# Wfc moved ahead of the attention, with the attention product on f16 halves

### Which function is being tuned?

```python
def _conv1x1_relu(x, w, b):
    y = jnp.einsum('oc,bchw->bohw', w, x) + b[None, :, None, None]
    return jax.nn.relu(y)
# rep = group norm of x (32 groups of 4 channels); x is (16, 128, 256, 64) f32
q = _conv1x1_relu(rep, wq, bq).transpose(0, 3, 2, 1)
k = _conv1x1_relu(rep, wk, bk).transpose(0, 3, 2, 1)
v = _conv1x1_relu(rep, wv, bv).transpose(0, 3, 2, 1)
attn = jnp.einsum('bwhc,bwgc->bwhg', q, k) / jnp.sqrt(C)
attn = jax.nn.softmax(attn, axis=-1)
out = jnp.einsum('bwhg,bwgc->bwhc', attn, v)
return x + _conv1x1_relu(out.transpose(0, 3, 2, 1), wfc, bfc)
```

### Which lines change?

Wfc is applied to v (fv = Wfc v, in f32, as one f32 matmul for each 128 tokens) ahead of the attention, since it commutes with the sum over tokens; bfc is added to fv, and what comes out of the attention product is the conv's result before its ReLU. fv and the transposed probabilities are split into f16 halves, and the attention product becomes three f16 products. The step that made o_hi, o_lo and Wfc on them is gone, and the ReLU and the sum with x are one VectorE instruction. 1/std of the group norm goes into the weights of q, k and v, once for each sample; x_hi and x_lo are then x less its mean. v is made like q and k (512 tokens at once) and transposed by the fv product. q, k and v are made two pairs ahead and have two buffers of halves. Both scalings of the probabilities are on GpSimd, x_lo is on VectorE, q_hi is on VectorE, fv_hi on ScalarE and fv_lo on GpSimd.

The new steps, of TensorE, ScalarE, GpSimd and VectorE in this order:

```diff
+            def step(i, par, buf, p, s):
                 nxt = 1 - par
                 if live(i):
...
+                    wait(pe, q_lo_done, i + 1)
                     wait(pe, k_lo_done, i + 1)
...
                     for w in range(PAIR):
                         wait(pe, exp_done[w], i)
                         for a in range(HALVES):
                             rows = slice(a * 128, (a + 1) * 128)
                             last = product(s_ps[w][:, a * H:(a + 1) * H],
...
+                                           [(q_hi[par][:, rows, w], k_hi[par][:, :, w]),
+                                            (q_hi[par][:, rows, w], k_lo[par][:, :, w]),
+                                            (q_lo[par][:, rows, w], k_hi[par][:, :, w])])
                         last.then_inc(s_in_psum[w], 1)
...
                 if live(i - 1):
...
                     for w in range(PAIR):
                         wait(pe, probs_done[w], i)
+                        wait(pe, pT_lo_done[w], i - 1)
                         for a in range(HALVES):
                             for b in range(HALVES):
                                 last = nc.tensor.transpose(t_ps[w][:, b * H + a * 128:b * H + (a + 1) * 128],
                                                            probs[nxt][w][:, a, b * 128:(b + 1) * 128], ident[:, :])
                         last.then_inc(t_in_psum[w], 1)
...
+                if live(i + 1):
+                    wait(pe, v32_done, i + 2)
+                    for t in range(PAIR * HALVES):
+                        w, tok = t // HALVES, slice(t % HALVES * 128, (t % HALVES + 1) * 128)
+                        last = nc.tensor.matmul(vf_ps[:, t * C:(t + 1) * C], v32[:, tok, w], wT[:, 3, :],
+                                                start=True, stop=True)
+                    last.then_inc(fv_in_psum, 1)
+                if live(i + 2):
+                    ahead = isinstance(p, int) and p + 2 >= PAIRS
+                    wb = 1 - buf if ahead else buf
+                    if isinstance(p, int) and p + 2 in (0, PAIRS):
+                        wait(pe, w_split_done, s + 2 if ahead else 1)
+                    wait(pe, x_lo_done, i + 3)
+                    for m, psum, evacuated, ready in ((0, q_hw, q32_done, q_in_psum), (1, k_hw, k32_done, k_in_psum),
+                                                      (2, v_hw, fv_done, v_in_psum)):
+                        wait(pe, evacuated, i + 2)
+                        product(psum, [(w_hi[wb][:, m, :], x_hi[par][:, :, :]), (w_lo[wb][:, m, :], x_hi[par][:, :, :]),
+                                       (w_hi[wb][:, m, :], x_lo[par][:, :, :])]).then_inc(ready, 1)
                 if live(i - 1):
...
+                    wait(pe, fv_lo_done, i)
+                    wait(pe, res_done, i - 1)
+                    for w in range(PAIR):
+                        wait(pe, pT_lo_done[w], i)
+                        last = product(u_ps[:, w * H:(w + 1) * H],
+                                       [pair for b in range(HALVES) for pair in
+                                        ((fv_hi[nxt][:, w * HALVES + b, :], pT_hi[w][:, b, :]),
+                                         (fv_lo[nxt][:, w * HALVES + b, :], pT_hi[w][:, b, :]),
+                                         (fv_hi[nxt][:, w * HALVES + b, :], pT_lo[w][:, b, :]))])
+                    last.then_inc(u_in_psum, 1)
...
+            def softmax_exp(i, par, w):
+                wait(act, max_done[w], i + 1)
+                wait(act, t_in_psum[w], i - 1)
                 for a in range(HALVES):
                     last = nc.scalar.activation(probs[par][w][:, a, :], s_ps[w][:, a * H:(a + 1) * H], ACT.Exp,
                                                 bias=negmax[w][:, a:a + 1], accum_out=sums[w][:, a:a + 1])
                 last.then_inc(exp_done[w], 1)
...
+            def step(i, par, buf, p, s):
                 nxt = 1 - par
+                if live(i):
+                    for w in range(PAIR):
+                        softmax_exp(i, par, w)
                 if live(i - 1):
...
+                    wait(act, u_in_psum, i - 1)
+                    for w in range(PAIR):
+                        wait(act, t_in_psum[w], i)
+                        nc.scalar.activation(pT_hi[w][:, :, :], t_ps[w][:, :].rearrange("p (b h) -> p b h", h=H),
+                                             ACT.Copy).then_inc(pT_hi_done[w], 1)
                 if live(i + 2):
...
+                    wait(act, q_in_psum, i + 3)
+                    wait(act, q_lo_done, i + 2)
                     nc.scalar.activation(q32[:, :, :], q_hw, ACT.Relu, bias=bq_scaled[:, :],
                                          scale=SCALE).then_inc(q32_done, 1)
...
+                    wait(act, k_in_psum, i + 3)
+                    wait(act, k_lo_done, i + 2)
                     nc.scalar.activation(k32[:, :, :], k_hw, ACT.Relu, bias=b_raw[:, 1:2]).then_inc(k32_done, 1)
...
+                    wait(act, v_in_psum, i + 3)
+                    nc.scalar.activation(v32[:, :, :], v_hw, ACT.Relu, bias=b_raw[:, 2:3]).then_inc(v32_done, 1)
+                if live(i + 3):
+                    ahead = isinstance(p, int) and p + 3 >= PAIRS
+                    col = (p + 3 - PAIRS if ahead else p + 3) * PAIR
+                    xb = 1 - buf if ahead else buf
+                    if isinstance(p, int) and p + 3 in (0, PAIRS):
+                        wait(act, mean_done, s + 2 if ahead else 1)
+                    wait(act, v_in_psum, i + 2)
+                    nc.scalar.activation(x_hi[nxt][:, :, :], Xhw[xb][:, :, bass.ds(col, PAIR)], ACT.Identity,
+                                         bias=neg_mean[xb][:, :]).then_inc(x_hi_done, 1)
                 if live(i + 1):
...
+                    wait(act, fv_done, i + 2)
+                    wait(act, u_in_psum, i)
+                    nc.scalar.activation(fv_hi[nxt][:, :, :], fv[:, :, :], ACT.Copy).then_inc(fv_hi_done, 1)
...
+            def step(i, par, buf, p, s):
                 nxt = 1 - par
...
+                if isinstance(p, int) and p == 26 and not (isinstance(s, int) and s == B - 1):
+                    reciprocal_std(s + 1, 1 - buf)
+                if live(i):
+                    for w in range(PAIR):
+                        wait(pool, rsum_done[w], i + 1)
+                        nc.gpsimd.tensor_tensor(
+                            probs[par][w][:, :, :], probs[par][w][:, :, :],
+                            rsum[w][:, :].rearrange("p (a o) -> p a o", o=1).to_broadcast([128, HALVES, H]),
+                            ALU.mult).then_inc(probs_done[w], 1)
                 if live(i + 2):
...
+                    wait(pool, q_hi_done, i + 3)
+                    nc.gpsimd.tensor_tensor(q_lo[par][:, :, :], q32[:, :, :], q_hi[par][:, :, :],
+                                            ALU.subtract).then_inc(q_lo_done, 1)
+                    wait(pool, k_hi_done, i + 3)
+                    nc.gpsimd.tensor_tensor(k_lo[par][:, :, :], k32[:, :, :], k_hi[par][:, :, :],
+                                            ALU.subtract).then_inc(k_lo_done, 1)
                 if live(i + 1):
...
+                    wait(pool, fv_hi_done, i + 2)
+                    nc.gpsimd.tensor_tensor(fv_lo[nxt][:, :, :], fv[:, :, :], fv_hi[nxt][:, :, :],
+                                            ALU.subtract).then_inc(fv_lo_done, 1)
...
+            def scale_weights(s, buf):
                 dve.wait_ge(rstd_done, s + 1)
...
+                chained(s, 12, nc.vector.tensor_scalar(w_std[:, :, :], wT[:, 0:3, :], rstd[buf][:, :], None, ALU.mult))
+                chained(s, 13, nc.vector.tensor_copy(w_hi[buf][:, :, :], w_std[:, :, :]))
+                nc.vector.tensor_tensor(w_lo[buf][:, :, :], w_std[:, :, :], w_hi[buf][:, :, :],
+                                        ALU.subtract).then_inc(w_split_done, 1)
+            def reciprocal_sum(i, w):
+                wait(dve, exp_done[w], i + 1)
+                wait(dve, probs_done[w], i)
+                nc.vector.reciprocal(rsum[w][:, :], sums[w][:, :]).then_inc(rsum_done[w], 1)
+            def step(i, par, buf, p, s, measured=(), loads=None, statistic=None):
                 nxt = 1 - par
...
                 if live(i):
...
+                    for w in range(PAIR):
                         wait(dve, s_in_psum[w], i + 1)
                         nc.vector.tensor_reduce(negmax[w][:, :], s_ps[w][:, :].rearrange("p (a g) -> p a g", g=H),
                                                 AX.X, ALU.max, negate=True).then_inc(max_done[w], 1)
...
+                if live(i + 2):
+                    ahead = isinstance(p, int) and p + 2 >= PAIRS
+                    col = (p + 2 - PAIRS if ahead else p + 2) * PAIR
+                    xb = 1 - buf if ahead else buf
+                    wait(dve, x_hi_done, i + 3)
+                    nc.vector.scalar_tensor_tensor(x_lo[par][:, :, :], Xhw[xb][:, :, bass.ds(col, PAIR)], mean[xb][:, :],
```

(180 more changed lines are left out.)

176 lines of the change are left out of this document (32 added, 144 removed).

### Where does the old version spend its time?

How to read it: one execution, slowest core, us unless ns; L and a number is a source line. 1 busy time by engine, 2 the same in 40 slices (tenths; PEclk the granted TensorE clock), 3 DMA queues, 4 the chain that set the end, 5 groups by cost and what they waited for, 6 DMA issues and landing times.

```text
span 3494.6 us, 76617 instructions
## 1 busy us (share of the span) xinstructions
PE 3414.3 (98%) x25094; PEld 2584.0 (74%) x25094; DVE 3264.3 (93%) x6904; ACT 3074.2 (88%) x7682; POOL 2284.0 (65%) x2070
## 2 busy tenths in 40 slices
PE   5999999999999999999999999999999999999996
PEld 3777777777777777777777777777777777777775
DVE  7999999999999999999999899998999989999885
ACT  4989899898998989989898898988989889898996
POOL 3666666666666666666666666666666666666664
PEclk9999999999999999999999999999999999999998
DMA  4004040040400404013040220403104040040202
GB/s 196 0 0 192 0 171 21 0 192 0 192 0 28 164 0 192 0 64 129 0 192 0 106 86 0 192 0 149 44 0 192 0 190 2 18 174 0 96 0 96
DMA packets 38090, 269.33 MB, mean 77 GB/s; under 512 B 4737, under 2 KB 5250, under 8 KB 5250
## 3 DMA queue, kind: packets, MB, share of 16 engines
q1 hardware_dynamic: 38018, 268.72, 19.4%
HBM read 134.48 MB, written 134.22 MB: 77 GB/s over the span
## 4 chain that ended last, share of the span: by engine, by line
PE 55%; DVE 40%; issue 3%; ACT 1%; POOL 0%; SPq 0%; DMA 0%; POOLq 0%; DVEq 0%; ACTq 0%
PE o_ps L203 15%; PE s_ps L203 12%; PE vf_ps L203 11%; PE t_ps L246 7%; DVE pieces L373 7%; DVE negmax_w L448 6%; PE q_ps L203 6%; PE k_ps L203 5%; DVE o_lo L452 4%; DVE x_sample L486 4%; DVE probs_w L429 4%; DVE probsT_w L467 4%; DVE v L437 4%; DVE xn L459 4%; DVE k_hi L464 2%
## 5 line engine op out<-in xcount | busy, mean ns | idle before, releaser
L340 POOL TENSOR_TENSOR probs_w<-probs_w,rsum_w 128x512 f32<-128x512 f32 x512 | 532.1, 1039 | 729.4 <-DVE rsum_w L443 729.4
L203 PE MATMUL o_ps<-probsT_w,v 128*128 128x256 f32 x4096 | 977.4, 381 | 0.5 <-ACT probsT_w L311 0.5
L284 ACT ACTIVATE probs_w<-s_ps,negmax_w 128x256 f32<-128x256 f32 x2048 | 946.0, 492 | 0.0
L203 PEld LDWEIGHTS o_ps<-probsT_w,v 128*128 128x128 f32 x4096 | 732.2, 189 | 209.3 <-ACT probsT_w L311 117.0
L350 POOL TENSOR_TENSOR k_lo<-k,k_hi 128x512 f16<-128x512 f32 x512 | 592.6, 1157 | 417.1 <-DVE k_hi L464 417.1
L448 DVE TENSOR_REDUCE negmax_w<-s_ps 128x2 f32<-128x512 f32 x1024 | 675.0, 681 | 4.1 <-PE s_ps L203 4.1
L305 ACT ACTIVATE q<-q_ps,bq_scaled 128x512 f32<-128x512 f32 x512 | 351.8, 687 | 337.5 <-PE q_ps L203 337.5
L346 POOL TENSOR_TENSOR x_lo<-xn,x_hi 128x512 f16<-128x512 f32 x512 | 595.8, 1164 | 1.6 <-ACT x_hi L296 1.6
L352 POOL TENSOR_TENSOR q_lo<-q,q_hi 128x512 f16<-128x512 f32 x512 | 596.7, 1165 | 0.0
L203 PE MATMUL s_ps<-k_hi,q_hi 128*128 128x256 f16 x2048 | 563.2, 275 | 5.5 <-POOL q_lo L352 5.4
L246 PEld LDWEIGHTS t_ps<-ident,probs_w 128*128 128x128 f32 x4096 | 478.9, 141 | 115.0 <-POOL probs_w L340 15.3
(11 more groups left out here) (67 smaller groups left out, 6853.2 us busy)
## 6 DMA issues: line engine op xcount, KB each, us to landing
x_sample<-in_x SPq DMA_DIRECT2D x128, 1024.0 KB, 7.4
out_x<-x_sample SPq DMA_DIRECT2D x128, 1024.0 KB, 9.4
w_raw<-in_L_conv_wq SPq DMA_DIRECT2D x1, 64.0 KB
w_raw<-in_L_conv_wk SPq DMA_DIRECT2D x1, 64.0 KB
w_raw<-in_L_conv_wv SPq DMA_DIRECT2D x1, 64.0 KB
w_raw<-in_L_conv_wfc SPq DMA_DIRECT2D x1, 64.0 KB
b_raw<-in_L_conv_bq SPq DMA_DIRECT2D x1, 0.5 KB
b_raw<-in_L_conv_bk SPq DMA_DIRECT2D x1, 0.5 KB
```

Source lines behind the costliest of these rows:

```text
L203: last = nc.tensor.matmul(psum, stationary, moving, start=(n == 0), stop=(n == len(pairs) - 1))
L284: last = nc.scalar.activation(probs[par][w][:, a, :], s_ps[w][:, a * H:(a + 1) * H], ACT.Exp, bias=negmax[w][:, a:a + 1], accum_out=sums[w ...
L340: nc.gpsimd.tensor_tensor(probs[nxt][1][:, :, :], probs[nxt][1][:, :, :], rsum[1][:, :].rearrange("p (a o) -> p a o", o=1).to_broadcast([1 ...
```

### What were the times without the change?

| | before |
|---|---|
| measured, median of 3 | 3496.69 us |
| profiled execution, its time (span) | 3494.6 us |
| TensorE matmuls busy | 3414.3 us (98%), 25094 instructions |
| TensorE weight loads | 2584.0 us (74%) |
| VectorE busy | 3264.3 us (93%), 6904 instructions |
| ScalarE busy | 3074.2 us (88%), 7682 instructions |
| GpSimd busy | 2284.0 us (65%), 2070 instructions |
| chain that ended last | TensorE 55%, VectorE 40%, issue 3%, ScalarE 1% |
| DMA | 269.33 MB, mean 77 GB/s |
| granted TensorE clock, mean | 0.996 |

### Did it help?

Slower: a run takes 9.9% more time than it did.

The changed kernel takes 3842.95 us (3840.67 to 3843.82, four runs) against 3496.64 us: 1.0991 of the time before, 95% interval 1.0976 to 1.1006, so 346 us slower.

The account below looks back on a forecast made before the run. TensorE was taken as the bound, VectorE nearly a second; of 109 us saved on TensorE, the ordered loop (6.6 us a pair against some 6.68) left about 45 us, giving 3450 us, between 3370 and 3560.

Parts of the forecast that it names:

- Net 512 columns less: 0.21 us a pair: TensorE, attention product, Wfc and fv: 512 fewer columns' worth a pair, 0.21 us, or 109 us over 512 pairs.
- gains x_lo and two pT_lo and fv, priced at 681 to 798 ns each: VectorE, work added per pair: x_lo, two pT_lo and fv at 681 to 798 ns each, and the q_hi cast.
- can barely follow: VectorE, gains and losses together: about 0.2 us less work, so it can barely keep up with TensorE.
- about 6.8 us: Ordered loop from scores to product, steps with two statistics: VectorE's links 5.6 us, last product half and residual sum some 1.2.
- in others TensorE sets some 6.45: Steps without two statistics: TensorE, not the loop, sets the time, some 6.45 us.
- About 45 us less: Whole kernel: 12 loop-bound steps in 32 give 6.6 us on average against some 6.68 before, about 45 us less.
- The strongest way to the other side: GpSimd and VectorE slow each other, or handover grows: about 3560 us; no chance of its own, slower overall 0.34.
- the loop through the engines itself adds 0.2 us to every pair: Alternative cause of about 3560 us: the loop through four engines adds 0.2 us of handover to every pair.

### Why was the prediction wrong?

It said 3450 us (3370 to 3560), and the measured 3842.95 us lies on the other side. The main cause is that x_lo, moved to VectorE, waits for GpSimd's instruction under way, and stands in a loop through VectorE and TensorE: in the 12 of a sample's 32 steps (a step is one pair) in which VectorE measures two pieces of statistics, all that it takes is paid, 7.59 us a step with the wait and 6.87 without it. With GpSimd's fv_lo cut to 8 columns, and nothing else changed but fv_lo's start values, x_lo fell from 1368 to 743 ns and the kernel from 3842.95 to 3632.58 us. The second cause is the chain of small VectorE instructions that makes the next sample's mean, 1/std and scaled weights, once a sample in its steps 24, 25 and 27: with it worked out for the first sample only, the kernel took 3723.88 us. With both taken away, and the work that this leaves out, it took 3481.30 us, under the 3496.91 us of the kernel before beside it.

- **"Net 512 columns less: 0.21 us a pair" on TensorE.** Right in kind. Where nothing else holds it, a step takes 6.43 us where the kernel before takes 6.58, 0.15 us less. Most of what is missing is fv: from its start to the next one's, an f32 instruction of fv takes 118 ns and a transpose, from which it was priced, 109 ns (medians), with eight to a pair, 0.07 us.
- **VectorE "gains x_lo and two pT_lo and fv, priced at 681 to 798 ns each", and "can barely follow".** This is the step that failed. fv (673 ns) and pT_lo (676 ns) came as priced, x_lo did not: 1368 ns. The price was taken from instructions that read PSUM (maxima, o_lo, the copy of the transposed probabilities), and those do not wait for GpSimd: o_lo took 786 ns with GpSimd idle at its start and 798 ns with over 0.6 us of a GpSimd instruction to go. x_lo reads x and x_hi from SBUF: 743 ns with GpSimd idle at its start, 1429 ns with over 0.6 us of a GpSimd instruction to go, and in each of the 498 cases with one running it ended 0.55 to 0.62 us after that. The kernel before had shown such a wait on a small scale: its xn, from SBUF to SBUF, took 568 ns with GpSimd idle (4 times) and 704 ns with up to 0.6 us of an instruction to go (507 times), ending 0.29 to 0.31 us after that. That the loss is this wait, and not two operands or a stride in themselves, the cut of fv_lo shows, since it left x_lo as it was. The Trainium skill, page "SBUF — State Buffer", section "Who interferes with whom", says that a VectorE instruction with two SBUF inputs contends with a GpSimd instruction that reads SBUF, and that what they contend for is an exclusive lock, where the order of issue decides who blocks; the 498 ends behind GpSimd's agree.
- **A loop of "about 6.8 us" in steps with two statistics, "in others TensorE sets some 6.45".** Right but for x_lo: without its wait for GpSimd the steps took 6.87 and 6.43 us. With it, steps with two took 7.59 us and steps with one 6.99. In these steps VectorE has no slack: behind x_lo come the reciprocals, the pieces, fv and pT_lo, and TensorE's v and attention product wait for them (TensorE idles 170 us ahead of v for fv, and 161 us ahead of q for x_lo, 27 of it at the start), then VectorE waits for the product (249 us), and the maxima and the next x_lo come after that.
- **"About 45 us less", with steps of statistics in the mix, but no chain.** This step failed too: the once-a-sample chain was put at nothing. The kernel before hides most of it (33.5 us for steps 23 to 27, where five plain ones take 32.9; TensorE idles there for 0.3 us a sample). After the change it stands ahead of fv and pT_lo in VectorE's order, TensorE idles for 2.2 to 2.5 us in each of the three steps with a part of it, and steps 23 to 27 take 41.6 us. Some of it is the same wait for GpSimd: the product of one column takes 929 ns on average where the kernel before has 160 ns for it, and the cast of the weights 1034 ns, against 359 the one time that GpSimd was idle. Leaving the chain out is worth 119 us, or 151 us where x_lo is free of its wait.
- **The strongest way to the other side** named the right thing first, GpSimd and VectorE slowing each other, and put the time at 3560 us, 110 us over the forecast. It cost 210 us by the run with fv_lo cut, 0.41 us a pair, and the chain came on top.
- **Its other half, that the loop through the engines itself adds 0.2 us to every pair,** holds only as far as the steps with two pieces (6.87 us with x_lo free of its wait, against 6.70 before). The order of the queues leaves the path without slack, and x_lo's wait and the chain fall on it.

What stays open: at six of the 15 boundaries between samples the last step takes 9.8 to 11.0 us in the changed kernel, where the others take some 6.7: about 22 us more in all. TensorE stands idle there for 2.6 to 3.0 us ahead of the scores, with no releaser that the trace names. The kernel before loses about 11 us at the same six, so some 11 us of the loss may lie here; no run took it apart. The cut of fv_lo also takes 0.96 us of GpSimd's own work from each pair. In the changed kernel the trace puts only 1.7 us of all idle time of the other engines down to GpSimd (0.9 ahead of fv, 0.7 ahead of the scaled weights), and GpSimd itself waited for VectorE in each pair before and after the cut. This speaks against GpSimd's own work as what set the pace, though no run separates it from the wait.

### What carries over to other kernels?

Price an instruction that moves to VectorE from rows with the same kind of operands, SBUF or PSUM, and look at what GpSimd does at that moment: two instructions that are both cheap can stand in each other's way, and the one on the path pays the other's whole remainder. When work is taken from the bounding engine, count the other engines' work in the order in which they do it, and write down what runs once a sample too: a loop without slack pays for all of it.

### What did the runs show of the hardware that was not expected?

- An instruction with one SBUF operand can wait for GpSimd too. x_lo as x less its mean, f32 from SBUF to f16 in SBUF, took 514 ns with GpSimd idle and 1162 ns with a GpSimd instruction that had over 0.6 us to go, and casts of the weights did the same (359 and 1079 ns). Not every instruction with one SBUF operand did: `bn_stats` of 512 columns took 668 ns with GpSimd idle and 670 ns with over 0.6 us to go. The Trainium skill, page "SBUF — State Buffer", section "Who interferes with whom", says that copy, cast and tensor_scalar can, where their operands meet its conditions, run in modes that use both SBUF ports, and that they then contend with GpSimd; 514 ns for 512 elements, less than the 743 ns of the form with two operands, agree.
- TensorE's granted clock fell to half, 1.2 GHz, for short stretches, most of them in the steps with the chain. In the run with fv_lo cut they add up to 123 us (35 stretches, 32 of them in those steps and 3 at the end of a sample; 27 us in the changed kernel, 7 in the one before, the very end not counted). Each of the 35 came just after TensorE had stood idle for 2.0 to 3.0 us; but of the changed kernel's 21 stands of over 2 us, its start and end left out, only 8 were followed by one. The timeline of the run with fv_lo cut:

```profile
1556.07 0.38 PE L190 MATMUL k_ps<-x_lo,w_hi 128*128 128x512 f16 x1
1558.77 0.39 PE L190 MATMUL vf_ps<-x_hi,w_hi 128*128 128x512 f16 x1 [2.32 <-DVE fv L456]
...
1559.70 0.42 PE L190 MATMUL u_ps<-pT_hi_w,fv_lo 128*128 128x256 f16 x1
...
1563.07 0.27 PE L190 MATMUL s_ps<-k_hi,q_hi 128*128 128x256 f16 x1
```

After 2.32 us without work, the second stand of 2 us or more in two steps, the 256-column matmuls take 0.42 us, and then 0.27 us again. The clock may be part of why removing the chain is worth 151 us beside the cut of fv_lo and 119 us in the changed kernel; no run separates it from the rest.
